# Local layers of a macaron block: another order of steps and PSUM banks, three buffers for raw weights, rounds without loops

### What does this kernel compute?

```python
def _layer(x, wqkv, qs, ksc, wo, lg, lb, w1, b1, w2, b2):   # the local layer
    h = shift_token(x)                    # half of the features come from the token before
    q, k, v = to_heads(h @ wqkv)          # 8 heads of 64
    q, k = rotary_xpos(l2norm(q) * qs, l2norm(k) * ksc)
    o = local_attention(q, k, v)          # window 128: a block sees itself and the block before
    x = x + o @ wo
    h = layernorm(shift_token(x)) * lg + lb
    a, g = jnp.split(h @ w1 + b1, 2, axis=-1)
    return x + (a * gelu(g)) @ w2 + b2
def _L0_ffn_ref(x, ...):                  # two layers
    for l in range(2):
        x = _layer(x, wqkv[l], ...)
    return x
def _L0_attn_ref(x, weight):              # global: 16 heads of 16, q = k = x, v = the whole row
    ...
x = x + 0.5 * _L0_ffn_ref(_layernorm(x), ...)
x = x + _L0_attn_ref(_layernorm(x), weight)
x = x + 0.5 * _L0_ffn_ref(_layernorm(x), ...)
```

### Which lines change?

The step tables and banks of the local rounds are replaced. Weight chunks of the local layers go through three buffers in place of two: the third is laid over `gx`, which until then were two tensors used in the global attention. The small vectors (`ln_g`, `ln_b`, `b1`) have their own semaphore and are loaded earlier, the casts of the chunks and the bias product `B` stand at other places in the tables, the wait on the bias product moves from the load of `w2` to the next load of `wqkv`, and the first `xnext` of call 1 is requested at the end of the global attention's loop. The two loops over rounds in each call are Python loops, so that all 16 rounds are written out.

```diff
--- before.py
+++ after.py
@@ -25,6 +25,7 @@
 QK_SCALE = 8.0
 EPS = 1e-5
 LAYERS = 2
+WB = 3
 SQ = 32
 ROUNDS = LAYERS * B
 UNITS = HEADS
@@ -35,41 +36,41 @@
 SHIFTED = P - 16
-PE_STEPS = ("Q2 v1 v2 S0 K2 Q3 K3 v3 +z0 +z1 S1 -n0 -n1 +k0 +q0 S2 -g0 -a0 -g1 +q1 -a1 S3 S4 -w0 -g2 -g3 S5 S6 "
-            "-a2 -a3 A0 A1 -w1 S7 +k1 -w2 -a4 -g4 A2 A3 -g5 +Q0 +q2 +k2 +Q1 -w3 A4 A5 -w4 -w5 +K0 +q3 W0 W1 A6 "
-            "A7 +k3 W2 W3 B +K1 +v0").split()
-
-
-ACT_STEPS = ("Qc3 Kc3 vh3 +zh0 +zh1 E0 -nh0 -nh1 i0 i1 +sk0 E1 +sq0 -G0 -G1 -u0 E2 -u1 +sq1 E3 i2 -G2 -G3 E4 "
-             "-u2 E5 E6 O0 +sk1 E7 -G4 -u3 O1 -G5 -u4 +Qc0 +Qc1 +sq2 -u5 +sk2 +Kc0 O2 +sq3 O3 f0 f1 +sk3 f2 "
-             "+Qc2 +vh0 +vh1 +Kc1 +Kc2 +vh2").split()
-
-
-DVE_STEPS = ("X0 -j0 +zl0 -j1 +zl1 X1 R0 -nl0 -nl1 i0 i1 +rk0 X2 R1 V0 +rq0 -y0 +ss0 V1 -y1 X3 R2 X4 i2 +rq1 V2 "
-             "R3 X5 V3 -y2 R4 X6 V4 -y3 R5 X7 P0 R6 V5 V6 +rk1 +ss1 R7 -y4 -y5 P1 V7 +rq2 -F -e +ss2 +rk2 +rq3 "
-             "P2 P3 +ss3 x B f0 +rk3 +Y f1 l r f2").split()
-
-
-SP_STEPS = ("+xin wq wo wf0 st0 st1 ld0 ld1 -old st2 st3 ld2 st4 ld3 st5 st6 ld4 wf1 ld5 st7 ld6 ld7 -keep res "
-            "shift wf2").split()
-
-
-POOL_STEPS = ("N0 N1 +b0 -ul0 +p0 -ul1 N2 N3 +b1 +d0 N4 -ul2 N5 N6 -ul3 N7 +c0 -ul4 -ul5 +d1 +p1 +b2 +p2 +c1 +b3 "
-              "+d2 +c2 +p3 +d3 +c3 s").split()
-
-
-BANKS = {"z": (2, 4),
-         "q": (2, 1, 3, 3),
-         "k": (4, 5, 1, 2),
-         "v": (3, 5, 4, 0),
-         "Q": (2, 2, 4, 5),
-         "K": (0, 1, 0, 1),
-         "S": (2, 0, 0, 2, 4, 4, 0, 0),
-         "A": (4, 4, 5, 4),
-         "n": (5, 3),
-         "g": (3, 0, 3, 2, 3, 5),
-         "a": (5, 0, 3, 2, 0),
-         "B": (0,)}
+PE_STEPS = ("S0 Q2 Q3 K2 v2 K3 S1 v3 +z0 +z1 -n0 S2 S3 -n1 +q0 +k0 -a0 -g0 -a1 -g1 -g2 S4 S5 -g3 -a2 -a3 S6 S7 "
+            "A0 -w0 -w1 A1 -g4 +q1 -g5 -a4 -w2 A2 A3 -w3 +k1 -w4 -w5 +k2 +Q0 A4 A5 +q2 W0 +q3 +k3 +K0 W1 B A6 "
+            "A7 W2 W3 +Q1 +v0 +K1 +v1").split()
+
+
+ACT_STEPS = ("Qc3 vh2 Kc3 E0 +zh0 vh3 +zh1 -nh0 E1 -nh1 E2 i0 i1 +sq0 +sk0 E3 i2 -G0 -G1 -u0 -u1 -G2 -G3 E4 E5 "
+             "E6 -u2 E7 -u3 -G4 O0 -u4 -G5 f0 +sq1 -u5 +sk1 O1 f1 +sk2 +sq2 +Qc0 +Kc0 O2 +sk3 +sq3 O3 +Qc1 +Kc1 "
+             "+vh0 +vh1 f2 +Kc2 +Qc2").split()
+
+
+DVE_STEPS = ("X0 -j0 X1 -j1 +zl0 R0 +zl1 -nl0 X2 R1 V0 -nl1 X3 V1 i0 i1 +rq0 R2 R3 +rk0 -y0 -y1 V2 X4 i2 V3 X5 "
+             "-y2 +ss0 R4 X6 V4 R5 X7 R6 -y3 V5 R7 V6 P0 -y4 -y5 f0 +rq1 V7 -F -e f1 +rk1 +ss1 P1 +ss2 +rq2 "
+             "+rk2 P2 +ss3 P3 B x +rq3 +rk3 +Y l r f2").split()
+
+
+SP_STEPS = ("+xin wq wo wf0 wf1 st0 st1 ld0 st2 ld1 -old st3 ld2 st4 ld3 st5 st6 ld4 wf2 ld5 st7 -keep ld6 ld7 "
+            "res shift").split()
+
+
+POOL_STEPS = ("N0 N1 N2 N3 -ul0 -ul1 +b0 +d0 N4 +p0 N5 -ul2 N6 -ul3 N7 -ul4 -ul5 +c0 +b1 +d1 +p1 +c1 +p2 +b2 +d2 "
+              "+c2 +p3 +b3 +d3 +c3 s").split()
+
+
+BANKS = {"z": (4, 0),
+         "q": (1, 3, 0, 2),
+         "k": (2, 2, 3, 4),
+         "v": (5, 1, 4, 5),
+         "Q": (4, 0, 0, 5),
+         "K": (5, 0, 1, 0),
+         "S": (2, 0, 2, 4, 0, 2, 4, 2),
+         "A": (0, 5, 1, 0),
+         "n": (1, 0),
+         "g": (0, 1, 4, 5, 5, 4),
+         "a": (3, 5, 0, 1, 2),
+         "B": (1,)}
 PE_DRAIN = [t for t in PE_STEPS if t[0] == "-"]
@@ -228,7 +229,8 @@
     wbuf = [sb(f"wbuf{r}", [P, 3 * INNER]) for r in range(2)]
-    gx = [sb(f"gx{r}", [P, NT, D]) for r in range(2)]
+    gx_both = sb("gx", [P, 2, NT, D])
+    gx = [gx_both[:, r] for r in range(2)]
     gn = sb("gn", [P, NT, D])
     gy0 = [sb(f"gy_{s}", [P, NT, D], F32R) for s in ("hi", "lo")]
     gst = sb("gst", [P, NT, 6])
@@ -328,7 +330,7 @@
     names = """apart consts x0_out x0_stats x0_var x0_rs x0_z stage
-        w_in0 w_in1 w_hi w_lo w_small rope_ok bias_mm bias_ok
+        w_in0 w_in1 w_in2 w_vec w_hi w_lo w_small rope_ok bias_mm bias_ok
         x_in xmid_in x_stored shift_in xold_in
         pe_z pe_q pe_k pe_v pe_qt pe_kt pe_s pe_av pe_wo pe_n pe_g pe_a pe_w2
         act_z act_sq act_sk act_v act_qt act_kt act_exp act_av act_n act_gate act_u
@@ -350,9 +352,9 @@
         done = " ".join(begun.values()).split() + [t for t in table if t.rstrip("0123456789") in front]
         return [t for t in table if load != LAYERS or t not in done]
-    def small_in(stage, last=9):
-
-        return 16 * (9 * min(stage, LAYERS) + 3 * max(stage - LAYERS, 0) + (last if stage < LAYERS else 3))
+    def vectors_in(stage):
+
+        return 16 * 6 * min(stage + 1, LAYERS)
     def stage_end(eng, k):
@@ -370,11 +372,11 @@
         a_round(n0, prev=False, load=2 * call)
         a_round(n0 + 1, early=2 * call + 1)
         a_round(n0 + 2)
-        with eng.Fori(0, B - 4) as j:
+        for j in range(B - 4):
             a_round(n0 + 3 + j)
         a_round(n0 + B - 1, switch=2 * call + 1)
         a_round(n0 + B, load=2 * call + 1, layer=1)
-        with eng.Fori(0, B - 2) as j:
+        for j in range(B - 2):
             a_round(n0 + B + 1 + j, final=B * (call + 1), layer=1)
         a_round(n0 + ROUNDS - 1, nxt=False, final=B * (call + 1), layer=1)
         last(n0 + ROUNDS - 1, B * (call + 1))
@@ -384,13 +386,23 @@
         return gw_[:, c // G_COLS, side, c % G_COLS, :]
+    def slot(k):
+
+        if G_BASE <= k < G_BASE + G_CHUNKS:
+            return (k - G_BASE) % 2
+        return (k - (G_CHUNKS if k >= G_BASE else 0)) % WB
+
+    def before_in_slot(k):
+
+        return [j for j in range(k) if slot(j) == slot(k)]
+
     def w_buf(k):
-        return wbuf[k % 2][:]
+        return wbuf[slot(k)][:] if slot(k) < 2 else gx_both[:].rearrange("p s t d -> p (s t d)")[:, 0:3 * INNER]
     def g_buf(c):
-        return wbuf[c % 2][:, 0:G_COLS * D]
+        return wbuf[slot(G_BASE + c)][:, 0:G_COLS * D]
     def w_base(stage):
@@ -402,7 +414,7 @@
     def chunk_in(eng, k):
-        eng.wait_ge(S[f"w_in{k % 2}"], 16 * sum(CHUNK_DMAS[k % 2:k + 1:2]))
+        eng.wait_ge(S[f"w_in{slot(k)}"], 16 * sum(CHUNK_DMAS[j] for j in before_in_slot(k) + [k]))
     def weights_done(eng, k):
@@ -455,10 +467,10 @@
             sp.dma_start(x_all[:, b * NT:(b + 1) * NT, :], tokens(x, b)).then_inc(S[f"x0_in{b}"], 16)
         def chunk(k, dst_src):
-            if k >= 2:
-                sp.wait_ge(S["w_lo"], k - 1)
+            if before_in_slot(k):
+                sp.wait_ge(S["w_lo"], before_in_slot(k)[-1] + 1)
             for dst, src in dst_src:
-                sp.dma_start(dst, src).then_inc(S[f"w_in{k % 2}"], 16)
+                sp.dma_start(dst, src).then_inc(S[f"w_in{slot(k)}"], 16)
         def w_qkv(stage):
             l, k = stage % LAYERS, w_base(stage)
@@ -474,6 +486,7 @@
         def w_qkv_rows(stage):
             l, k = stage % LAYERS, w_base(stage)
+            need(sp, S["bias_mm"], min(stage, LAYERS))
             for kt in range(KD):
                 chunk(k + kt, [(w_buf(k + kt), wqkv[l, kt * P:(kt + 1) * P, :])])
@@ -488,22 +501,21 @@
         def w_vectors(stage):
             l = stage % LAYERS
-            sp.dma_start(lnp[l][:, 0, :], ln_g[l].rearrange("(k p) -> p k", p=P)).then_inc(S["w_small"], 16)
-            sp.dma_start(lnp[l][:, 1, :], ln_b[l].rearrange("(k p) -> p k", p=P)).then_inc(S["w_small"], 16)
+            sp.dma_start(lnp[l][:, 0, :], ln_g[l].rearrange("(k p) -> p k", p=P)).then_inc(S["w_vec"], 16)
+            sp.dma_start(lnp[l][:, 1, :], ln_b[l].rearrange("(k p) -> p k", p=P)).then_inc(S["w_vec"], 16)
             b1v = b1t[l][:].rearrange("p (j c) -> p c j", c=2)
             for c in range(2):
                 lo = HID * (1 - c)
                 sp.dma_start(b1v[:, c, 0:FJ], b1[l, lo:lo + FJ * P].rearrange("(j p) -> p j", p=P)
-                             ).then_inc(S["w_small"], 16)
+                             ).then_inc(S["w_vec"], 16)
                 p0 = P // 2 * (1 - c)
                 sp.dma_start(b1v[p0:p0 + HR, c, FJ:FJ + 1], b1[l, lo + FJ * P:lo + HID].rearrange("(p o) -> p o", o=1)
-                             ).then_inc(S["w_small"], 16)
+                             ).then_inc(S["w_vec"], 16)
         def w_2(stage):
             l, k = stage % LAYERS, w_base(stage) + W_A
             v = w_buf(k + 2).rearrange("p (k d) -> p k d", d=D)
-            sp.wait_ge(S["bias_mm"], min(stage + 1, LAYERS))
             chunk(k + 2, [(v[:, 0:FJ, :], w2[l, 0:FJ * P, :].rearrange("(k p) d -> p k d", p=P)),
                           (v[0:HR, FJ, :], w2[l, FJ * P:HID, :]), (v[HR:HR + 1, FJ, :], b2[l:l + 1, :])])
@@ -596,12 +608,15 @@
                         sp.dma_start(f32(at[lo:lo + 2 * GS, :]), src).then_inc(S[f"g_row{pp % 2}"], 16)
         def w_g(c):
+            if c < KD:
+                sp.wait_ge(S["bias_mm"], LAYERS)
             chunk(G_BASE + c, [(g_buf(c).rearrange("p (k d) -> p k d", d=D),
                                 g_w[c * G_COLS * P:(c + 1) * G_COLS * P, :].rearrange("(k p) d -> p k d", p=P))])
         for call in range(2):
             def first(n, call=call):
                 x_ahead(n, None)
+                w_vectors(0)
```

(15 more changed lines are left out.)

### What did one profiled run look like?

The page is one execution under the profiler, slowest core; times in us unless marked ns, Lnnn a source line. Parts: engine busy times, 40 slices in busy tenths (PEclk is TensorE's granted clock), DMA queues, the critical chain, the costliest instruction groups (busy, mean ns, idle before and its releaser), DMA issues.

```text
span 3782.6 us, 72921 instructions
## 1 busy us (share of the span) xinstructions
PE 3475.8 (92%) x21152; PEld 2843.0 (75%) x21152; DVE 2639.0 (70%) x7104; ACT 2076.9 (55%) x4840; POOL 2267.5 (60%) x2307
## 2 busy tenths in 40 slices
PE   4799998999999799999999999995999988899997
PEld 2577777777777588888888888874787777677775
DVE  6677877688888365565555655655877877788884
ACT  2475775567667244444444444443766765667563
POOL 4577666557766355555555555654676766566762
PEclk9899999899999899999999999997999999999998
DMA  4443344434434431222212212104343444334433
GB/s 140 137 151 126 114 142 133 127 111 148 152 115 157 106 73 46 46 52 57 46 45 52 57 46 51 63 17 142 128 152 111 138 136 138 115 122 147 134 110 105
DMA packets 425434, 396.05 MB, mean 105 GB/s; under 512 B 139292, under 2 KB 373416, under 8 KB 425128
## 3 DMA queue, kind: packets, MB, share of 16 engines
q1 hardware_dynamic: 425128, 392.57, 34.5%
HBM read 224.67 MB, written 159.38 MB: 102 GB/s over the span
## 4 chain that ended last, share of the span: by engine, by line
PE 61%; DVE 14%; issue 10%; ACT 7%; POOL 4%; DMA 2%; SPq 1%; DVEq 1%; ACTq 0%; POOLq 0%
PE psum L1446 17%; PE psum L1447 16%; PE psum L1448 16%; PE psum L1582 4%; DVE probs L1152 3%; PE psum L1668 3%; ACT probs L910 3%; PE psum L1554 2%; DVE p_blocks L1174 1%; PE psum L1565 1%; POOL probs L770 1%; ACT L910 1%; DVE turned_qk L1121 1%; DVE nb L1160 1%; POOL ge_lo L809 1%
## 5 line engine op out<-in xcount | busy, mean ns | idle before, releaser
L809 POOL TENSOR_TENSOR ge_lo<-ge,ge_hi 128x512 fp32r<-128x512 f32 x512 | 672.6, 1316 | 528.6 <-PE psum L1448 287.8
L770 POOL TENSOR_SCALAR probs<-probs,rz 128x256 f32<-128x256 f32 (+1 forms) x1024 | 444.0, 453 | 557.6 <-DVE rz L1166 557.6
L983 ACT ACTIVATE ge<-psum 128x512 f32<-128x512 f32 x512 | 306.3, 598 | 669.4 <-PE psum L1668 664.7
L1343 DVE CAST ge_hi<-ge 128x512 fp32r<-128x512 f32 x512 | 266.0, 522 | 505.8 <-ACT ge L983 503.8
L910 ACT ACTIVATE probs<-probs,nb,rq 128x256 f32<-128x256 f32 (+1 forms) x1024 | 574.8, 564 | 51.0 <-DVE nb L1160 49.8
L1152 DVE CUSTOM_DVE_ANT_0 probs<-psum,mask 128x256 f32<-128x256 f32 (+1 forms) x1024 | 336.7, 383 | 96.0 <-issue 47.0
L745 POOL TENSOR_TENSOR rinv<-ssq,minus_half 128x16 f32<-128x16 f32 x124 | 366.2, 2954 | 24.4 <-DVE ssq L1136 17.5
L1446 PE MATMUL psum<-wqkv_hi,hT_hi 128*128 128x512 f32 x768 | 341.7, 445 | 27.0 <-issue 16.8
L1174 DVE STREAM_TRANSPOSE p_blocks<-probs 128x384 f32<-128x384 f32 (+1 forms) x384 | 291.2, 784 | 62.3 <-POOL probs L770 59.6
L1446 PE MATMUL psum<-nT_hi,w_hi 128*128 128x512 f32 x704 | 292.9, 416 | 33.5 <-ACT gate L931 23.9
L1447 PE MATMUL psum<-wqkv_hi,hT_lo 128*128 128x512 f32 x768 | 315.0, 410 | 0.0
(11 more groups left out here) (153 smaller groups left out, 9796.9 us busy)
## 6 DMA issues: line engine op xcount, KB each, us to landing
p_turned<-p_blocks SPq DMA_DIRECT2D x128, 512.0 KB, 2.6
pT<-p_turned SPq DMA_DIRECT2D x512, 128.0 KB, 3.0
p_turned<-p_blocks SPq DMA_DIRECT2D x128, 384.0 KB, 2.6
pT<-p_turned SPq DMA_DIRECT2D x512, 96.0 KB, 2.5
xnext<-stream SPq DMA_DIRECT2D x32, 512.0 KB, 3.9
xmid<-stream SPq DMA_DIRECT2D x32, 512.0 KB, 3.9
gaT<-y_turned SPq DMA_DIRECT2D x256, 64.0 KB, 2.0
y_turned<-probs SPq DMA_DIRECT2D x192, 64.0 KB, 2.9
```

The source lines that it names most:

```text
L770: last = nc.gpsimd.tensor_scalar(pu, pu, rz[:, h, t:t + 1], 1.0, ALU.mult, ALU.mult)
L809: nc.gpsimd.tensor_tensor(ges[1][:, k % 4, :], ge[:, k % 4, :], f32(ges[0][:, k % 4, :]), ALU.subtract).then_inc(S["g_lo"], 1)
L983: nc.scalar.activation(ge[:, k % 4, :], RB[k % 2], ACT.Exp, scale=GSCALE, accum_out=gz[:, h, t:t + 1]).then_inc(S["g_exp"], 1)
```

### How fast was the old version?

| | |
|---|---|
| median of 3 runs | 3782.51 us |
| profiled execution, its own time | 3784.34 us |
| span in the trace | 3782.6 us |
| TensorE matmuls busy | 3475.8 us (92%), 21152 instructions |
| TensorE weight loads busy | 2843.0 us (75%) |
| VectorE busy | 2639.0 us (70%) |
| GpSimd busy | 2267.5 us (60%) |
| ScalarE busy | 2076.9 us (55%) |
| mean granted TensorE clock | 0.968 |
| chain that ended last: PE / DVE / issue / ACT | 61% / 14% / 10% / 7% |
| PE busy, 1500 to 2500 us (global attention) | 990.0 of 1000 us |

### What was predicted before the run?

TensorE was taken to bound the local rounds, so only its standing stretches could gain: 38 (seams and waits without a releaser) + 19 (weights) + 8 (clock) = 65 us off, less some 5 for collisions: 3722 us, range 3670 to 3780 us.

### Faster or slower?

New time over old: 0.9826, so faster.

After the change the kernel takes 3716.51 us (median of 4 runs, 3714.53 to 3718.34) against 3782.29 us before (4 runs): a ratio of 0.9826, 95% interval 0.9809 to 0.9843, 66 us less. The profiled execution has a span of 3712.6 us; TensorE's matmuls are busy 3451.2 us (93%), VectorE 2640.1 us (71%), and the mean granted clock is 0.979 in place of 0.968.

What follows compares the result with a forecast made beforehand.

Steps and rivals of the forecast that it cites:

- TensorE bounds the full rounds: Undisturbed local rounds: TensorE busy 98.70 and 97.58 of 100 us, so no more than a few per cent can come from them.
- The seams: Loop seams, once per looped round: TensorE's 21.2 us wait for VectorE at the input's turn should vanish once written out.
- Two waits of 8.4 us without a releaser: TensorE's waits, read as loop exit into code not yet there; should vanish when written out, 16.8 us.
- Half of the 38.4 us: Change of weights: three buffers and moved casts start loads earlier; casts cost the same, so half is counted, 19 us.
- The new order of steps: Local rounds' step tables: same steps, and undisturbed rounds leave only 1.3 to 2.4 us in 100; counted as zero.
- new collisions: A deduction from the summed gain of 65 us: some 5 us lost.
- a way in which the change could lose: VectorE answers TensorE later: 3 us more in 32 rounds, 96 us, outweighs the gain, 3813 us; slower by over 0.2%: 0.14.
- The clock, 8 us: Change of weights, where the clock falls to 0.85: removing idle time keeps the clock up, estimated at 8 us.

### Why was the prediction right, and where its steps were wrong?

The kernel was forecast at 3722 us, 60 us less, and took 3716.51 us, 66 us less. That TensorE bounds the full rounds, so that the gain had to come from the stretches where it stands, was right. That the total came out so near was partly luck: some terms were wrong, and their errors offset one another.

- **Main cause: the loops over rounds.** With nothing but the two loops written out, the kernel before fell from 3780.8 to 3729.8 us, 51 of the 66 us. With them written out on VectorE alone it took 3737.8 us, so it is VectorE's jump back: in two of the four loops VectorE stands 3.2 to 4.5 us at each seam, where some of its code is fetched again (4 packets of an instruction queue at each of these seams, none at seven of the eight seams of the other two loops), in rounds in which, once written out, TensorE is idle for only 1.3 us in 100; and rounds of 72 to 75 us became rounds of 69.1 us. With the loops put back into the kernel after, the stalls returned and it took 3741.5 us, 25 us more. So the share of the loops in the 66 us depends on what they are combined with: 51 us under the old tables, 25 us under the new ones, whose full rounds are longer.
- **The seams were counted at 21.2 us: mechanism right, size too small.** The forecast read the chain as pausing at the seam once in each looped round; it does so in two of the four loops only. The 21.2 us were the wait of one step of TensorE (the input's turn). The same stall also lengthens the waits of later steps and the last rounds; measured by itself it is 51 us. It can be read as rounds of 72.1 to 75.2 us against 69.1 us in the same trace: the four stretches of full rounds are together 43 us longer than with the loops written out, and the last stretch holds 4 us more.
- **Two waits of 8.4 us without a releaser were read as the exit from a loop, 16.8 us to be saved: wrong.** With all loops written out they are still 16.8 us, and after the change 21.7 us. They are waits for fresh weights: at the change of layers of the kernel before, ScalarE casts the new projection weights (2.84 us from 600.25 us), VectorE forms the low halves behind it (3.41 us from 602.77 us), and TensorE's first product with them comes at 606.29 us after 8.40 us of idle time. These two errors, 30 us too little and 17 us too much, half hid each other.
- **Half of the 38.4 us that TensorE waited for low halves of fresh weights was to go, by the third buffer and other places of the casts: right in size (19.1 us are left), and it needed both.** The half was a guess that came out. Old tables with three buffers wait 37.5 us, new tables with two buffers 32.9 us, and the kernel then takes 3733.9 us, 17 us more.
- **The new order of steps was counted as zero: the sum is zero, the parts are not.** A full round takes 70.27 us where the old order takes 69.08 us; over 22 rounds that is 25 us lost, against 22 us won net elsewhere, at the changes of layers, the first round of call 1 and the ends; the start is 3 us longer. The forecast set 5 us aside for new collisions; the full rounds alone lose five times that. One of them can be seen: a small product of VectorE (128x4) lasts 3.2 us in 24 rounds and each time ends within 0.03 us of the end of GpSimd's last of three operations in a row, and TensorE's scores wait behind it. With the old tables in the new code the kernel takes 3715.0 us, the same as with the new. The forecast also named a way in which the change could lose, VectorE answering TensorE later in the new order at 3 us a round; it did happen, at 1.2 us in a full round.
- **Not in the sum: the early request of `xnext`.** TensorE's wait for that transfer at the start of call 1, 13.7 us before, is gone; with the request put back late the kernel takes 3727.3 us, 10.7 us more.
- **The clock, 8 us, wasn't isolated.** The granted clock rose from 0.968 to 0.979 over the span, and with the loops alone written out to 0.974; at 700 to 800 us, where TensorE's busy time grew from 86.73 to 91.46 us, it rose from 0.85 to 0.93. No run separates what the clock gave from what the shorter waits gave.

The account in medians, in one order of making the changes: 51 us less for the loops; 15 us less for the other new code (third buffer, early request, loads and waits moved) under the old tables, of which the early request makes some 9 us (the end of the global attention and the first round of call 1 go from 228.7 to 220.0 us) to 11 us (its own run, under the new tables); and 2 us more, no difference beyond noise, for the new tables. In the other order the new tables and code come first, with 39 us, and the loops after them, with 25 us.

### What carries over to other kernels?

Where a loop's rounds are written out elsewhere in the same program, compare the length of a round inside and outside the loop: the difference, times the rounds, is a first estimate of the price of the loop (43 us in the full rounds here, 51 us measured), and one wait at the seam understates it (21.2 us). It can be tested on one engine at a time, and the packets of the instruction queues in a window around a seam tell the loops that fetch code again (4 packets, a stall of 3.2 to 4.5 us) from those that don't (none or one, 0.7 us). When several things change at once, price the steady rounds and the transitions separately, since a total of zero can be 25 us lost and 22 us won.

### What was not expected of the hardware?

A jump back on VectorE cost 3.2 to 4.5 us in two loops and 0.7 us in two others of the same program, and the same two loops were the dear ones under another step table (4.08 to 4.67 us at three of the seams). The dear seams each came with 4 packets on an instruction queue within 8 us, seven of the eight cheap ones with none and the eighth with one. With VectorE written out the queue moved 14 packets less in all, 173 for 187. TensorE, ScalarE, GpSimd and SyncE kept their loops in that run and the rounds still lasted 69.2 us.

A product of VectorE over 128x4 elements lasted 0.17 us in most places and 3.2 us where three TENSOR_TENSOR operations of GpSimd ran in a row, ending within 0.03 us of the end of the last of them, in all 24 cases of that length. The trace shows that they coincide; no run moved the one to see the other go.
